# Scores and key rows as 64-row tiles, logits as 32-column tiles, stored units of layer 3 in two rounded parts, fillers on TensorE and a new order

## The edit

Five things are done, and the order of steps is new on every engine.

- Scores and key rows: each matmul over all 128 rows becomes matmuls over 64 rows (two heads); the two 64-row tiles write different banks. The key rows go to another bank than the scores, and stand before them instead of behind the exponentials.
- Logits: eight matmuls of 128 positions against 8 columns become four of 256 positions, each with a 32-column weight tile in its own column group, then a copy by ScalarE and two transposes.
- Stored units: ScalarE makes a rounded high part (two slots), GpSimd (even units) or VectorE (odd units) the low part, and layer 3 takes three rounded matmuls in place of one float32 matmul.
- The matmul that zeroed the sum's bank is dropped; the first sums start it instead.
- 109 "busy" matmuls (128 x 128 float32, results unread) stand in TensorE's early order.

The loads of the own head's data and of W2's weights are issued later, W2's transposes use the banks of W1's, and its scaling and splitting stand behind the first attention.

```diff
 PLAN = {
+    "busy": (1, ... 10, 13, ... 29, 32, ... 43, 46, ... 57, 60, ... 63, 65, 70, ... 89, 91, ... 94, 96, ... 101, 103, 104,
+        115, ... 131, 134, ... 137),
-    "weights_T": (9, 10, 12, 13),
+    "weights_T": (64, 69, 107, 109),
-    "scores": (14, 15, 43, 44, 90, 95, 120, 121),
-    "key_rows": (16, 17, 49, 52, 97, 100, 126, 127),
+    "key_rows": (67, 153, 201, 236),
+    "scores": (68, 154, 202, 231),
...
         def logits_ps(b):
-            return bank[:, 0:TQ * E].rearrange("p (i e) -> p i e", e=E)
+            return bank[:, 0:GROUP], bank[:, GROUP:2 * GROUP]
...
         def weights_bank(n, j):
-            return ps[:, (1, 7, 5, 6)[2 * n + j]]
+            return ps[:, (1, 7)[j]]
...
-                load_chan(0)
-                load_own(0)
-                sp.dma_start(w_T[W2][:], w_T_ins[W2]).then_inc(w_T_loaded[W2], 16)
                 for k in range(RING, NCH):
                     load_chunk(k)
-                    if k % CPB == 2:
+                    if k == 4:
+                        load_chan(0)
+                        load_own(0)
+                    if k == 6:
+                        sp.dma_start(w_T[W2][:], w_T_ins[W2]).then_inc(w_T_loaded[W2], 16)
+                    if k % CPB == CPB - 1:
                         load_chan(k // CPB)
                         load_own(k // CPB)
...
+                    if s == "stored_low_even":
+                        a = 2 * b
+                        pool.wait_ge(stored_hi_ready, a + 1)
+                        pool.tensor_tensor(stored_lo[a][:], h2[a][:], stored_hi[:, a % STORED_SLOTS].bitcast(F32),
+                                           ALU.subtract).then_inc(stored_lo_even, 1)
...
                 def layer3_stored(a):
...
-                    pe.wait_ge(stored_weighed, a + 1)
-                    pe.matmul(acc(b, j), wo_raw[:, e], h2[a][:], start=(e == 0), stop=(e == E - 1)).then_inc(stored_added, 1)
+                    pe.wait_ge(stored_hi_ready, a + 1)
+                    pe.matmul(z, wo_hi[:, e], stored_hi[:, a % STORED_SLOTS], start=(e == 0), stop=False)
+                    pe.matmul(z, wo_lo[:, e], stored_hi[:, a % STORED_SLOTS], start=False, stop=False)
+                    pe.wait_ge((stored_lo_even, stored_lo_odd)[a % 2], a // 2 + 1)
+                    pe.matmul(z, wo_hi[:, e], stored_lo[a][:], start=False, stop=(e == E - 1)).then_inc(stored_added, 1)
...
                         if q == 0 and j == 0:
-                            pe.matmul(ps[:, 0, 0:FH * C], zeros[:], table[:, 0:FH * C], start=True, stop=False)
...
                     if s == "scores":
-                        pe.matmul(att_ps[:, half], q_T[:, half], k_T[:, half].rearrange("p g c -> p (g c)"),
-                                  start=True, stop=True).then_inc(scores_full, 1)
+                        for m in range(FH):
+                            for r in range(P // ROWS):
+                                span = slice(r * ROWS, (r + 1) * ROWS)
+                                mm = pe.matmul(att_ps[:, r, m * SPANS * C:(m + 1) * SPANS * C], q_T[span, m],
+                                               k_T[span, m].rearrange("p g c -> p (g c)"), start=True, stop=True)
...
                     if s == "key_rows":
-                        pe.wait_ge(exped, HEADS * b + HG * (half + 1))
-                        for i in range(HG):
-                            mm = pe.matmul(att_ps[:, half, i * C:(i + 1) * C], head_rows[:, i], xm_T[:, half],
-                                           start=True, stop=True)
+                        pe.wait_ge(xm_ready, b + 1)
+                        for n in range(HG):
+                            m, i = divmod(n, SPANS)
+                            for r in range(P // ROWS):
+                                span = slice(r * ROWS, (r + 1) * ROWS)
+                                mm = pe.matmul(tok_ps[:, r, n * C:(n + 1) * C], head_rows[span, i], xm_T[span, m],
+                                               start=True, stop=True)
...
                     if s == "logits":
-                        for i in range(TQ):
-                            mm = pe.matmul(logits_ps(b)[:, i], x1[:, b, i * P:(i + 1) * P], wr_centred[:],
+                        for g in range(QUADS):
+                            mm = pe.matmul(logits_ps(b)[0][g * HD:(g + 1) * HD], wr_centred[:], x1[:, b, g * GROUP:(g + 1) * GROUP],
                                            start=True, stop=True)
+                    if s == "logits_T":
+                        for i in range(GROUP // P):
+                            mm = pe.transpose(logits_ps(b)[1][:, i * P:(i + 1) * P], logits_raw[:, i * P:(i + 1) * P], ident)
...
+                    if s == "busy":
+                        if b == 0:
+                            pe.wait_ge(table_loaded, 16)
+                            pe.wait_ge(wr_centred_ready, 1)
+                        pe.matmul(ps[:, 2, 0:P], ident, ident, start=True, stop=True)
...
+                    if s == "stored_high":
+                        act.wait_ge(stored_weighed, b + 1)
+                        wait(act, stored_added, b - STORED_SLOTS + 1)
+                        act.activation(stored_hi[:, b % STORED_SLOTS], h2[b][:], ACT.Copy).then_inc(stored_hi_ready, 1)
...
+                    if s == "stored_low_odd":
+                        a = 2 * b + 1
+                        dve.wait_ge(stored_hi_ready, a + 1)
+                        dve.tensor_tensor(stored_lo[a][:], h2[a][:], stored_hi[:, a % STORED_SLOTS].bitcast(F32),
+                                          ALU.subtract).then_inc(stored_lo_odd, 1)
```

More of the change, by code:

```diff
@@ L32 @@
 UPB = E * HALVES
-WHOLE = 0
 STORE = 32
 OUT_SLOTS = 4
+STORED_SLOTS = 2
+SPANS = 2
+ROWS = SPANS * HD
+QUADS = P // HD
+GROUP = N // QUADS
 LN_C_EPS = 1e-6
@@ L43 @@
 ADDED = tuple((b, j) for b in (0, 2, 1, 3) for j in range(HALVES))
-FIRST_OVER = STORE - (10 if WHOLE else 8)
-TABLE = {"ident": P, "column_of": HD, "centre": P, "prm": 5 * 2 * E, "bq": FH, "se1": R, "wr": E, "br": E, "se2": C}
+FIRST_OVER = STORE - 8
+TABLE = {"ident": P, "column_of": HD, "centre": P, "prm": 5 * 2 * E, "bq": FH, "se1": R, "wr": HD, "br": E, "se2": C}
 TABLE_AT = dict(zip(TABLE, np.cumsum([0] + list(TABLE.values())).tolist()))
@@ L106 @@
[L106 to L114, removed]
@@ L132 @@
-    "params": (0,),
-    "pick": (1, 2, 3, 4, 6, 7, 8, 10, 11, 12, 13, 14, 15, 17, 18, 19),
+    "busy": (1, 2, 3, 4, 5, 6, 7, 8, 9, 10, 13, 14, 15, 16, 17, 18, 19, 20, 21, 22, 23, 24, 25, 26, 27, 28, 29, 32,
[4 rows of a table added]
+    "sum": (11, 12, 30, 31, 44, 45, 58, 59, 110, 111, 113, 114, 140, 141, 146, 147, 156, 157, 161, 162, 175, 176, 196,
+        197, 203, 204, 205, 206, 208, 209, 221, 222),
+    "weights_T": (64, 69, 107, 109),
+    "proj": (66, 151, 200, 226),
+    "key_rows": (67, 153, 201, 236),
+    "scores": (68, 154, 202, 231),
@@ new lines @@
+    "se1": (90, 163, 212, 241),
+    "se2": (95, 168, 214, 242),
+    "attn_T": (102, 171, 215, 245),
+    "values": (105, 106, 173, 174, 217, 218, 247, 248),
+    "x1_T": (108, 112, 177, 179, 220, 223, 250, 252),
+    "xn_T": (132, 133, 186, 187, 229, 230, 259, 261),
[3 rows of a table added]
+    "logits": (139, 189, 233, 254),
+    "logits_T": (142, 191, 235, 256),
[3 rows of a table added]
+    "route_T": (260,),
+    "bo_rows": (273,),
+    "layer3": (None,) * 32 + (276, 278, 283, 289, 293, 298, 303, 304, 308, 309, 310, 313, 327, 328, 331, 341, 343,
[3 rows of a table added]
@@ new lines @@
+    "stats": (0, 1, 2, 3, 7, 8, 9, 10, 12, 13, 14, 15, 17, 18, 19, 20, 24, 26, 28, 29, 36, 38, 41, 42, 44, 47, 48, 50,
+        53, 54, 55, 58, 61, 64, 66, 69, 72, 73, 75, 76, 82, 88, 89, 91, 95, 96, 97, 104, 105, 106, 108, 111, 115, 118,
+        119, 121, 123, 125, 126, 127, 135, 138, 140, 141),
+    "var": (4, 11, 16, 21, 39, 43, 51, 59, 70, 77, 92, 114, 116, 122, 129, 143),
+    "prm_var": (5,),
+    "wr_centre": (6,),
+    "w1_sum": (22,),
+    "centre": (23, 68, 124, 148),
+    "low_weights": (25, 33, 52, 60),
@@ new lines @@
+    "k_copy": (27, 74, 128, 152),
+    "top": (30, 31, 79, 80, 132, 133, 155, 156),
+    "gate_sum": (32, 34, 81, 83, 134, 136, 160, 161),
+    "se_in": (35, 84, 137, 162),
+    "se_relu": (37, 86, 139, 164),
+    "gate": (40, 93, 142, 165),
+    "x1": (45, 46, 98, 99, 146, 147, 168, 169),
+    "norm_t": (49, 102, 149, 171),
+    "xn_low": (56, 57, 109, 110, 153, 154, 177, 178),
+    "logits_add": (62, 113, 157, 172),
[3 rows of a table added]
+    "route_shift": (173,),
+    "route_share": (175,),
+    "weigh": (None,) * 32 + (185, 186, 191, 193, 197, 198, 202, 207, 208, 213, 215, 219, 225, 229, 234, 236, 238, 246,
+        247, 254, 258, 259, 264, 268, 271, 274, 276, 280, 282, 290, 292, 297),
@@ new lines @@
+    "low2": (None,) * 32 + (187, 188, 192, 195, 199, 201, 204, 210, 211, 217, 218, 221, 227, 231, 235, 241, 242, 250,
+        251, 256, 260, 262, 267, 270, 273, 277, 279, 286, 288, 293, 296, 298),
```

(150 more changed lines are left out.)

85 lines of the change are left out of this document (16 added, 69 removed), and 33 rows, old and new, of the table PLAN.

## The computation

```python
# attention: 8 heads of 32 frequencies, scores between 128 channels, per batch
xm = mean over T of LN_c(x)                    # (B, C, F)
q, k = xm @ Wq.T + bq, xm @ Wk.T
w = softmax(qh @ kh.T * scale)                 # per head, 128 x 128
y = w @ v                                      # v: all T x 32 columns of the head
s = sigmoid(relu(mean(y) @ W1.T) @ W2.T)       # squeeze-and-excite gate over channels
x = x + y * s
# experts: tokens are the positions, 128 channels each
t = LN_t(x)
route = softmax(mean over batch of t @ Wr + br)
h = relu(bn1(t @ W1[e])); h = relu(bn2(h @ W2[e])); y_e = h @ Wo[e] + bo[e]
x = x + sum over e of route[e] * y_e
```

## Baseline

| | before |
|---|---|
| median of 3 runs | 267.93 us (267.21 to 268.57) |
| profiled execution, its own time | 269.73 us |
| its span on the slowest core | 267.9 us |
| span of the 8 cores | 262.4 to 267.9 us |
| TensorE matmul busy | 231.1 us, 86% |
| VectorE busy | 192.7 us, 72% |
| ScalarE busy | 128.6 us, 48% |
| GpSimd busy | 93.9 us, 35% |
| chain of waits | TensorE 66%, VectorE 12%, ScalarE 8%, DMA 7% |

### Its profile

One profiled execution on the slowest core, in us unless ns is written; L12 is line 12 of the kernel. 1 busy time (PEld: TensorE's weight loads), 2 busy tenths in 40 slices (PEclk: granted clock), 3 DMA queues, 4 the chain that ended last, 5 costly groups with the idle time before them and its releaser, 6 DMA issues.

```text
span 267.9 us, 4424 instructions; the slowest of 8 cores (262.4 to 267.9 us)
## 1 busy us (share of the span) xinstructions
PE 231.1 (86%) x1443; PEld 166.8 (62%) x1443; DVE 192.7 (72%) x520; ACT 128.6 (48%) x316; POOL 93.9 (35%) x155
## 2 busy tenths in 40 slices
PE   0036845939999999999999999999999999999995
PEld 0025725727867778777677776545576675777773
DVE  0595398599899898977965873634277864788995
ACT  1112961053466669545796697512052450445451
POOL 3086002234222132520013020999999940000000
PEclk9999797597799999999999999889999999999999
DMA  6999991355827336000200004950010000200202
GB/s 182 287 325 381 337 277 57 106 210 152 314 81 242 110 127 237 2 2 0 79 0 2 1 5 116 313 207 1 0 59 22 0 0 0 81 1 0 78 4 78
DMA packets 6607, 29.99 MB, mean 112 GB/s; under 512 B 744, under 2 KB 816, under 8 KB 4536
## 3 DMA queue, kind: packets, MB, share of 16 engines
q1 hardware_dynamic: 6584, 29.70, 33.6%
HBM read 27.57 MB, written 2.13 MB: 111 GB/s over the span
## 4 chain that ended last, share of the span: by engine, by line
PE 66%; DVE 12%; ACT 8%; DMA 7%; issue 3%; POOL 2%; SPq 0%; DVEq 0%; POOLq 0%; ACTq 0%
PE ps L620 11%; PE ps L661 5%; PE ps L579 5%; PE ps L607 5%; DVE bn L906 5%; PE ps L582 4%; PE ps L610 4%; PE ps L608 4%; PE ps L580 4%; PE ps L685 3%; DMA route_T<-route_rows 3%; DMA table_sb<-table 3%; PE ps L728 3%; DVE x_pos L974 2%; PE ps L636 2%
## 5 line engine op out<-in xcount | busy, mean ns | idle before, releaser
L843 ACT ACTIVATE h_hi<-ps 128x512 fp32r<-128x512 f32 x64 | 38.3, 598 | 46.7 <-PE ps L610 34.5
L1028 DVE SCALAR_TENSOR_TENSOR h_lo<-ps,h_hi 128x512 fp32r<-128x512 f32 x64 | 43.3, 684 | 8.9 <-ACT h_hi L843 8.6
L906 DVE BATCH_NORM_STATS2 bn<-ring 128x6 f32<-128x256 f32 x128 | 44.7, 411 | 0.0
L555 POOL TENSOR_TENSOR h<-h,w_buf 128x512 f32<-128x512 f32 x32 | 39.9, 1290 | 12.5 <-DMA w_buf<-route_rows 12.5
L1035 DVE SCALAR_TENSOR_TENSOR ps<-ps,prm,w_buf 128x512 f32<-128x512 f32 x32 | 23.8, 758 | 16.1 <-PE ps L610 16.0
L620 PE MATMUL ps<-h,wo_raw 128*128 128x512 f32 x64 | 31.6, 609 | 0.0
L1042 DVE SCALAR_TENSOR_TENSOR h_lo<-ps,h_hi 128x512 fp32r<-128x512 f32 x32 | 21.7, 686 | 12.9 <-ACT h_hi L857 12.6
L607 PE MATMUL ps<-h_hi,w_hi 128*128 128x512 f32 x64 | 30.4, 475 | 0.6 <-ACT h L852 0.2
L857 ACT ACTIVATE h_hi<-ps 128x512 fp32r<-128x512 f32 x32 | 18.9, 599 | 24.0 <-DVE ps L1035 11.9
L579 PE MATMUL ps<-xn_hi,w_hi 128*128 128x512 f32 x64 | 29.4, 460 | 0.2 <-ACT xn_hi L835 0.2
L661 PE MATMUL ps<-ring,pick 128*32 128x128 f32 x512 | 22.6, 322 | 5.7 <-POOL pick L537 5.7
(11 more groups left out here) (130 smaller groups left out, 408.2 us busy)
## 6 DMA issues: line engine op xcount, KB each, us to landing
ring<-x_pos SPq DMA_DIRECT2D x16, 1024.0 KB, 7.0
w_buf<-route_rows SPq DMA_DIRECT2D x8, 512.0 KB, 10.4
x<-x_chan SPq DMA_DIRECT2D x4, 512.0 KB, 10.8
x_own<-x_own_in SPq DMA_DIRECT2D x4, 512.0 KB, 12.2
out<-x SPq DMA_DIRECT2D x8, 256.0 KB, 2.1
w_T_sb<-w_T SPq DMA_DIRECT2D x2, 512.0 KB, 18.1
wqk_sb<-wqk_T SPq DMA_DIRECT2D x1, 512.0 KB, 16.3
wo_raw<-wo SPq DMA_DIRECT2D x1, 512.0 KB, 3.2
```

The lines of the kernel that those rows point to most:

```text
L555: pool.tensor_tensor(h2[b][:], h2[b][:], w_buf[:, e, columns(j)], ALU.mult).then_inc(stored_weighed, 1)
L843: act.activation(h1_hi[:, b % 2], z, ACT.Relu).then_inc(h1_hi_ready, 1)
L906: op = dve.bn_stats(bn6[:, k % 2, h], chunk_view(k)[:, h].rearrange("p c j -> p (c j)"))
L1028: dve.scalar_tensor_tensor(h1_lo[:, b % 2], ps[:, bank1(b)], 0.0, h1_hi[:, b % 2].bitcast(F32), ALU.max, ALU.subtract).then_inc(h1_lo_read ...
```

## Timing with the edit

The kernel now needs 2.5% less time.

The changed kernel takes 260.91 us (median of 4 runs, 259.8 to 263.1) against 268.25 us for the kernel before: 0.9753 of it, 95% interval 0.9718 to 0.9789. So it is about 7 us faster, where 17 were forecast. The profiled execution took 261.52 us, with a span of 259.6 us.

The account below looks back on a forecast made before the run. It took TensorE to bound the kernel from about 62 us, and loads, statistics and the first attention before; savings of 5.4, 6 and 6 us gave 267.9 - 17.4 = 250.5 us, predicted as 250, range 241 to 260.

Parts of the forecast that it names:

- 5.4 us from the stored units: Layer 3, last stage: three rounded passes cut a stored unit from 0.86 to 0.69 us, times 32 units: 5.4 us.
- 6 from the attention stage: Attention stage: half of TensorE's other 12.5 us counted, as VectorE is eight or nine tenths busy there: 6 us.
- 6 from the early stage: Early: key rows leave the path behind the exponentials, fillers lift the clock, W2's preparation moves later: an estimated 6 us.
- the 5.4 us lie in the TensorE-bound last stage and should arrive whole: Last stage: TensorE sets its time, so the stored units' whole 5.4 us should come off the kernel.
- on engines "with room": Last stage: 32 ScalarE copies, 16 GpSimd and 16 VectorE subtractions added without a price; ScalarE at four to six tenths.
- 12.5 us of TensorE's saving: Attention stage: key rows and scores 8.2 us, logits 2.6, dropped zero matmuls 1.7; half counted, 6 us.

## Review

### Why the forecast of 250 us missed

**The direction was right and TensorE's pieces became about as short as forecast; where the time arrives was wrong.** The forecast had three terms: 5.4 us from the stored units (three rounded passes in place of a float32 matmul) in the last stage, 6 from the attention stage, 6 from the early stage. By stages of the profiled executions 0.7, 0.9 and 6.7 us came. The measured gain, 268.25 to 260.91 us, is about what the tile forms of scores, key rows and logits are worth in the new order: with these matmuls issued twice, which makes them about as dear as before, the kernel took 267.65 us, 1.0015 (0.9978 to 1.0051) of the kernel before. That is the main cause of the gain. Everything else in the change adds up to nothing: its early lead is given back, most of it in the attention stage.

**The step that failed first: "the 5.4 us lie in the TensorE-bound last stage and should arrive whole".** TensorE's saving is real, but it was paid for with 16 subtractions on VectorE, which the forecast added without a price, on engines "with room", with a figure for ScalarE's room only. VectorE was 66.2 us busy in that stage of 98.4 us before, and 81.7 of 97.6 after. Each subtraction took 1.15 us on average and up to 1.80, where its neighbours take 0.68; that is 18.4 us in all. TensorE, in its fixed order, waits for what VectorE hands over late (3.2 us of such waits in the stage), and the stage shrank by 0.7 us. With VectorE's subtractions left out and TensorE's matmuls unchanged, these waits were 0.2 us, the last stage took 92.4 us and the kernel 254.59; that is the missing 5 to 6 us. GpSimd was 4.5 us less busy in the stage then, too. With the stored units put back to one float32 matmul, the kernel took 259.11 us, so the split as made is worth nothing or costs up to 2 us. Without VectorE's subtractions it is worth 4.5 us against that, near the 5.4 forecast.

Why 1.15 us: these subtractions read both operands from SBUF, and they lengthen where GpSimd's multiplies and subtractions, which read SBUF too, run beside them. Two of the 16 ran while GpSimd was idle and took 0.69 us each; ten ran with GpSimd busy throughout and took 0.78 to 1.80. VectorE's instructions of that size with one operand in PSUM keep 0.67 to 0.76 us in the same trace. The Trainium skill states this in SBUF — State Buffer, Who interferes with whom: a DVE instruction with two SBUF inputs contends with a GpSimd instruction that reads SBUF. The trace agrees by 0.69 against 1.80 us and by GpSimd's multiplies, 1.42 us on average in the changed kernel and 1.30 without the subtractions; no run took GpSimd's work away alone.

**The attention stage: the forecast's 6 us match what the tile forms are worth there by luck, and a loss beside them was not counted.** The forecast put 12.5 us of TensorE's saving into this stage and took half, because VectorE is eight or nine tenths busy there. TensorE's busy time in the stage fell by 7.3 us only, in part because the first batch's scores and key rows run before it. Of what the tile forms save there nearly all arrives, not half: issued twice they add 6.7 us of TensorE's busy time and 6.0 us to the stage (105.0 and 111.0 us). VectorE isn't the reason either: with VectorE's statistics halved it was 8.6 us less busy in the stage, which was only 1.0 us shorter. And the forecast charged the new order nothing. At about equal TensorE cost the stage takes 111.0 us in the new order, with the logits' extra hop (a copy by ScalarE and two transposes), against 105.9 in the old one; TensorE idles 7.9 us in it against 2.1. That gives back 5 us of the early lead.

**The early stage: the lead came, one reason given for it was wrong, and the lead didn't last.** The first matmul of layer 1 started 6.7 us earlier (56.9 in place of 63.6 us), about the 6 us forecast. The fillers (109 matmuls whose results nobody reads), which were to bring part of it by the clock, bring nothing: without them the kernel took 261.27 us, 0.9783 (0.9754 to 0.9813) against 0.9753 (0.9718 to 0.9789). They hold the granted clock at full (1.00 in place of 0.92 over that stage) and shorten the projection from 3.69 to 1.95 us, but they stand ahead of the sums and put off the first mean from 27.5 to 30.4 us. What is left of the lead, key rows ahead of the scores and the later preparation of W2, was not run alone, so what brought the lead is not shown.

**What stays open:** which steps of the new order leave TensorE idle in the attention stage, and how much of it is the logits' hop. The tile forms alone, put into the old order, took 278.96 us, with waits of 2.4 us for the logits' copy and 3.4 us for a low part; that run doesn't separate order and hop, and it leaves open what the tile forms are worth outside the new order.

### What to carry to other kernels

A saving on the busiest engine is worth what the next engine allows: before counting a cheaper matmul form, add the work that feeds it to the other engine's busy time in that same stage, at the price it has beside its neighbours, not alone. A new order has a price of its own: compare the idle time of the leading engine by stage before and after, and test a suspected saving by putting its cost back in place. A lead early in the kernel is not a gain until it is still there at the last event that all paths share.

### What the runs showed of the hardware

A float32 subtraction of 128x512 with both operands in SBUF took between 0.68 and 1.80 us on VectorE, 0.69 with GpSimd idle and the longest amid GpSimd's multiplies of SBUF operands; instructions of the same size with an operand in PSUM kept 0.67 to 0.76. Matmuls on two 64-row tiles overlapped about fully: 16 instructions took 1.09 us, as 8 of the 128-row form had. Fillers that kept TensorE's granted clock at 1.00 for the first 57 us (0.92 without them) made single pieces up to 1.9 times faster (3.69 to 1.95 us) and the kernel no faster.
